# Softmaxes head by head on ScalarE and column-tiled weighted sums in a four-layer decoder kernel

## The chip, the cores and the metric

One Trainium2 chip, all 8 cores. Each core takes 4 of the 32 batch elements through the whole decoder and needs nothing from the others. The metric is the device time of the slowest core in microseconds, from one launch.

## The reference

Four layers, each of a self-attention, a cross-attention to a context of 77 rows and a feed-forward part, on x of 32 x 128 tokens x 128 features, all in fp32. After each part, x = layernorm(x + part(x)). The diff touches four of the twelve parts, all of them softmax attentions with 16 heads:

```python
# l0x and l2x: heads of 8 (128 features / 16), queries from x, keys and values from the context
scores = einsum('bhtd,bhsd->bhts', q, k) / sqrt(8)      # l0x adds a mask, l2x adds a bias in_fside (16 x 128 x 77)
out = einsum('bhts,bhsd->bthd', softmax(scores), v).reshape(B, T, 128) @ Wp + bp
# l1a: heads of 64 (1024 features), windows of 32 on x itself, 128 keys with a band mask
# l1x: heads of 64, 77 context keys, output times tanh(gate)
attn = softmax(einsum('bqhd,bkhd->bhqk', q * 64 ** -0.5, k))
out = einsum('bhqk,bkhd->bqhd', attn, v).reshape(B, T, 1024) @ w_out
```

The other eight: l0a (quantized self-attention), l0f and l2f (mixtures of experts), l1f and l3f (ternary feed-forward), l2a and l3a (linear attentions; l3a shares the code of l1a and l1x with kind "linear"), l3x (two more linear attentions).

## The kernel before

**Stages and lanes.** Each of the twelve parts is a stage, named as above. A stage works on two lanes (suffix 0 and 1 in the order lists; l1f, l3x and l3f have four), and lane p takes the batch elements p and p + 2 of the core's four. Here such an element is called a unit. Each lane has its own four PSUM banks, `bank[p][0]` to `bank[p][3]`.

**Order.** Every engine runs one fixed program. A stage gives each engine a generator per lane, whose `yield`s cut it into steps, and the table ORDER has for each engine a list of lane names with repeat counts, which says whose step comes next. So the order of the work of two lanes and of neighbouring stages on an engine is fixed by these lists, and the engines meet by semaphores.

**Heads of 8** (`small_head_attention`, l0x and l2x). GpSimd spreads the keys into a block form (L530), so that one matmul gives the scores of six heads (L600; chunks of 6, 6 and 4 heads). l2x adds its bias on VectorE (L731). VectorE takes the maximum of each head (L736) and subtracts it (L738), ScalarE takes the exponential of the whole chunk (L700), and VectorE sums each head (L744), inverts (L746) and spreads the reciprocals (L748). TensorE transposes the 16 heads in four groups (L613), ScalarE copies them out (L707), and 16 matmuls accumulate into one bank (L629): the values lie in a tile `v` in which each head has 128 columns, zero but for its own 8, so each matmul adds its 8 output rows and zeros for the others. The reciprocals are transposed (L624), copied (L714) and multiplied in on VectorE (L753). The output projection is L650.

**Heads of 64** (`wide_head_attention`; l1a, l1x and l3a). Projections for queries, keys and values (L1105, L1115, L1125), copied by ScalarE (L1238, L1244, L1249) and VectorE (L1324). Scores in l1a and l3a: 64 rows per head, two heads of a pair in the two halves of the array's rows (L1146), and in l1a a band matmul (L1151). In l1x two heads per matmul (L1135). For the soft kinds VectorE takes maxima (L1342) and subtracts (L1344), ScalarE exponentiates (L1262), TensorE transposes (L1164), ScalarE copies out (L1268). The weighted sum of a head (L1176) has the turned weights as weights of the array and the values with a column of ones (65 columns) as moving side, so that column 64 is the softmax's sum. VectorE inverts it (L1358) and multiplies (L1360), TensorE transposes the result (L1184, 8 per unit), ScalarE copies it to oT (L1277), and L1194 makes the output from it.

## Time and profile before

| | us |
|---|---|
| median of 3 runs | 564.7 |
| lowest and highest run | 544.13 and 565.91 |
| the profiled execution's own time | 547.53 |
| its span on the slowest core (core 1) | 545.7 |
| TensorE (PE) busy | 442.2 |
| VectorE (DVE) busy | 379.2 |
| ScalarE (ACT) busy | 191.7 |
| GpSimd (POOL) busy | 116.0 |

PE is TensorE's matmuls and PEld its weight loads, which overlap. The span is from the first to the last instruction of one core; the time of the execution is 1.8 us longer. Matmuls are pipelined and each fp32 matmul leaves two records, so a single record's duration (about 275 ns) is not what it costs; the length of a group in the chain divided by its records is.

### The profile page before, as it was taken

The page shows a single profiled execution, that of the slowest core. Times are in us where ns is not written, and L with a number is a line of the kernel's source. Part 1 is how long each engine was busy: PE and PEld are TensorE (multiplying, and loading weights), DVE is VectorE, ACT ScalarE, POOL GpSimd, SP SyncE. Part 2 cuts the span into 40 slices and gives each one's busy share as a digit, 9 for nine tenths or more (in the row PEclk, how much of TensorE's full clock was granted, in tenths as well). Part 3 has the DMA queues.
Part 4 walks back from the last instruction along what each step waited for, and adds up shares of the span by engine and source line. Part 5 has one row for each costly group of instructions (what it writes and reads, how often), then busy time and mean ns, then how long its engine had stood idle before and what let it go on. Part 6 is the DMA issues. An engine that isn't in the chain of part 4 may idle for free.

```text
span 545.7 us, 8454 instructions; the slowest of 8 cores (531.7 to 545.7 us)
## 1 busy us (share of the span) xinstructions
PE 442.2 (81%) x3000; PEld 368.8 (68%) x3000; DVE 379.2 (69%) x1140; ACT 191.7 (35%) x440; POOL 116.0 (21%) x139
## 2 busy tenths in 40 slices
PE   3268798979999999999248889899999997877633
PEld 2146586867987879989136568778978896666411
DVE  3979767765666527577876489664663667798897
ACT  2233325425535345455131245462211213211321
POOL 5052011120025121031271412100000001225311
PEclk9579976979999999998655689999999999787855
DMA  7500300000004000200070001600400130000000
GB/s 189 192 0 1 85 4 1 1 2 1 1 0 155 2 2 1 73 0 2 0 207 18 0 2 21 211 2 1 154 2 1 38 111 2 1 1 0 2 0 20
DMA packets 10128, 20.55 MB, mean 38 GB/s; under 512 B 2502, under 2 KB 6278, under 8 KB 9574
## 3 DMA queue, kind: packets, MB, share of 16 engines
q1 hardware_dynamic: 10086, 20.01, 12.9%
q8 instruction: 24, 0.39, 0.3%
q14 instruction: 18, 0.15, 0.1%
HBM read 19.75 MB, written 0.26 MB: 37 GB/s over the span
## 4 chain that ended last, share of the span: by engine, by line
PE 57%; DVE 18%; issue 11%; ACT 6%; DMA 3%; POOL 2%; SPq 1%; POOLq 0%; DVEq 0%; ACTq 0%; PEldq 0%; PEld 0%
PE bank L1176 7%; PE bank L1105 4%; PE bank L1125 4%; PE bank L1115 4%; PE bank L1194 4%; PE bank L863 3%; PE bank L1146 3%; PE bank L1164 3%; PE bank L629 3%; PE bank L600 3%; DMA l2f_w_l2f_w<-in_l2f_w 2%; PE bank L851 2%; PE bank L852 2%; PE bank L1937 2%; PE bank L1184 2%
## 5 line engine op out<-in xcount | busy, mean ns | idle before, releaser
L945 DVE TENSOR_TENSOR l2f_h<-l2f_sg,bank 128x256 f32<-128x256 f32 x32 | 12.9, 418 | 14.8 <-ACT l2f_sg L896 14.5
L896 ACT ACTIVATE l2f_sg<-bank 128x256 f32<-128x256 f32 x32 | 11.8, 383 | 25.8 <-PE bank L852 25.8
L1937 PE MATMUL bank<-l3x_w_l3x_wo,l3x_lt 128*128 128x128 f32 x128 | 19.6, 318 | 0.5 <-DVE l3x_lt L2000 0.2
L1937 PEld LDWEIGHTS bank<-l3x_w_l3x_wo,l3x_lt 128*128 128x128 f32 x128 | 18.8, 232 | 1.2 <-POOL l3x_lt L2000 0.8
L851 PE MATMUL bank<-l2f_xT,l2f_w_l2f_w 128*128 128x256 f32 x64 | 19.4, 384 | 0.1
L863 PEld LDWEIGHTS bank<-l2f_w_l2f_w,l2f_h 128*128 128x128 f32 x128 | 17.6, 191 | 2.7 <-DVE l2f_h L945 1.3
L863 PE MATMUL bank<-l2f_w_l2f_w,l2f_h 128*128 128x128 f32 x128 | 18.8, 279 | 0.3 <-DVE l2f_h L945 0.2
L1348 DVE TENSOR_TENSOR l3a_w<-bank,w_const 128x512 f32<-128x512 f32 x16 | 10.2, 683 | 12.7 <-PE bank L1146 12.7
L852 PE MATMUL bank<-l2f_xT,l2f_w_l2f_w 128*128 128x256 f32 x64 | 19.0, 379 | 0.0
L629 PE MATMUL bank<-l0x_eT,l0x_v 96*128 96x128 f32 x128 | 17.8, 290 | 0.9 <-ACT l0x_eT L707 0.9
L629 PEld LDWEIGHTS bank<-l0x_eT,l0x_v 96*128 96x128 f32 x128 | 16.9, 207 | 1.4 <-issue 1.4
L629 PE MATMUL bank<-l2x_eT,l2x_v 96*128 96x128 f32 x128 | 16.0, 275 | 0.0
L1594 POOL TENSOR_TENSOR l1x_n_rstd<-l1x_n_ve,w_const 128x1 f32<-128x1 f32 x8 | 4.5, 568 | 52.0 <-DVE l1x_n_ve L1578 52.0
L629 PEld LDWEIGHTS bank<-l2x_eT,l2x_v 96*128 96x128 f32 x128 | 15.3, 192 | 0.1
L1594 POOL TENSOR_TENSOR l1f_n_rstd<-l1f_n_ve,w_const 128x1 f32<-128x1 f32 x12 | 8.3, 694 | 31.6 <-DVE l1f_n_ve L1578 31.6
L1262 ACT ACTIVATE l1a_e<-l1a_e 128x512 f32<-128x512 f32 x16 | 9.6, 629 | 15.0 <-DVE l1a_e L1344 15.0
L1176 PE MATMUL bank<-l1a_v,l1a_w 128*128 128x65 f32 x128 | 14.8, 274 | 0.1
L1176 PEld LDWEIGHTS bank<-l1a_v,l1a_w 128*128 128x128 f32 x128 | 14.6, 192 | 0.3 <-ACT l1a_w L1268 0.3
L1176 PE MATMUL bank<-l3a_v,l3a_w 128*128 128x65 f32 x128 | 14.8, 274 | 0.0
L1176 PE MATMUL bank<-l1x_v,l1x_w 96*128 96x65 f32 x128 | 14.8, 273 | 0.0
L1342 DVE TENSOR_REDUCE l1a_top<-bank 128x4 f32<-128x512 f32 x16 | 10.9, 684 | 5.4 <-PE bank L1151 5.4
L1176 PEld LDWEIGHTS bank<-l3a_v,l3a_w 128*128 128x128 f32 x128 | 14.6, 192 | 0.0
(529 smaller groups left out, 1309.7 us busy)
## 6 DMA issues: line engine op xcount, KB each, us to landing
l2x_fb<-in_fside SPq DMA_DIRECT2D x4, 616.0 KB, 9.1
l2f_w_l2f_w<-in_l2f_w SPq DMA_DIRECT2D x1, 2048.0 KB, 11.1
w_l1a_qkv<-in_l1a_qkv SPq DMA_DIRECT2D x1, 1536.0 KB, 9.6
l1x_w_l1x_wkv<-in_l1x_wkv SPq DMA_DIRECT2D x1, 1024.0 KB, 8.3
l2f_w_l2f_w<-in_l2f_w SPq DMA_DIRECT2D x1, 1024.0 KB, 13.2
l3x_w_l3x_wo<-in_l3x_wo SPq DMA_DIRECT2D x2, 512.0 KB, 4.6
l1f_w_l1f_wide<-in_l1f_wide SPq DMA_DIRECT2D x1, 960.0 KB, 5.9
w_l1a_out<-in_l1a_out SPq DMA_DIRECT2D x1, 512.0 KB, 11.2
```

Of the source, the lines that this page charges most:

```text
L600: last = pe.matmul(out, q[:, p, :], kspread[:, p, h0:h1, :], start=True, stop=not masked)
L629: last = pe.matmul(bank[p][PV][:, 0:T], v[:, p, h * D:(h + 1) * D], eT[:, p, h, :], start=(h == 0), stop=(h == HEADS - 1))
L851: pe.matmul(pg(c, p)[0:m, :], wg, res.xT[:, p, :], start=True, stop=True)
L852: pe.matmul(pu(c, p)[0:m, :], wu, res.xT[:, p, :], start=True, stop=True).then_inc(hidden_done[p], 1)
L863: last = pe.matmul(ybank(y, p)[:, b * D:(b + 1) * D], h[:, p, c % buffers, b * T:(b + 1) * T], w, start=(k == 0 and b == 0), stop=(k == le ...
L1105: last = pe.matmul(bank[p][Q[half]][:, (c % 4) * T:(c % 4 + 1) * T], wq[:, c * 128:(c + 1) * 128], xT[:, p, :], start=True, stop=True)
L1115: last = pe.matmul(bank[p][KB[half]][:, (c % 4) * K:(c % 4 + 1) * K], wk[:, c * 128:(c + 1) * 128], src, start=True, stop=True)
L1125: pe.matmul(bank[p][V[half]][0:K, :], src, wv[:, half * 512:(half + 1) * 512], start=True, stop=True).then_inc(v_done, 1)
L1146: last[a] = pe.matmul(bank[p][2 * half + a][:, at * K:(at + 1) * K], whole[rows, p, f, :], padded[rows, p, f, :], start=(at == 0), stop=(k ...
L1176: last = pe.matmul(bank[p][OB[c]][:, (h - h0) * (HD + 1):(h - h0 + 1) * (HD + 1)], w[:, p, place[h], :], v[:, p, h, :], start=True, stop=True)
L1194: last = pe.matmul(bank[p][Y][:, 0:D], oT[:, c, :], wo[:, c, :], start=(c == 0), stop=(c == 7 and not bias_row))
L1937: last = pe.matmul(self.area(t, 0), self.lt[:, t, r * T:(r + 1) * T], self.wo[:, r, :], start=(r == 0), stop=(r == self.R - 1))
```

## The change

1. Softmax. VectorE computes the negated maximum only. ScalarE takes each head by itself, straight from PSUM (l2x: from SBUF, where the bias was added): `exp(score + bias)` with the negated maximum as per-partition bias, and keeps the head's sum with `accum_out`. The subtractions and, for heads of 8, the sum on VectorE go.
2. Heads of 8. The transposing groups take heads c, 4 + c, 8 + c, 12 + c; the weighted sums are 32 columns wide, head 4i + c goes to output partitions 32i to 32i + 31, and the four c accumulate. The tile `v` has 32 + 8 columns a head in place of 128 + 8.
3. Heads of 64, soft kinds. The values (64 columns) are now the array's weights and the turned weights move (128 columns); the two heads of a pair go to output partitions 0 to 63 and 64 to 127, so the output comes out already transposed, in two banks (PV). The reciprocals of the sums are spread over the now free query tile by GpSimd, transposed by TensorE into banks RT, copied to oT by ScalarE, and VectorE multiplies the output in PSUM with them. oT has a buffer per lane. l3a keeps the old way.
4. The fills of `v`, and the semaphores for it, go in l1a and shrink elsewhere. The four order lists are new as wholes.

The diff, cut:

```diff
 ORDER = {
     "tensor": """
-        l0a0*2 l0a1 l0a0 l0x0 l0a1*2 l0a0*2 l0x0 l0a1 l0x0 l0a1 l0x1 l0x0 l0x1 l0x0*4 l0x1 l0x0*5 l0x1*2 l0x0
+        l0a0 l0a1 l0a0 l0x0 l0a1 l0x1 l0a0 l0a1 l0a0*2 l0x0 l0a1 l0x0 l0a1 l0x1 l0a1 l0x0*3 l0x1 l0x0 l0x1
...
 def small_head_attention(core, name, bq, bk, bv, bp, masked, biased):
-    v = st.sb("v", [KP, LANES, HEADS * (D + hd)])
+    v = st.sb("v", [KP, LANES, HEADS * (TILE + hd)])        # TILE = 32
...
-                    last = pe.transpose(bank[p][c][0:S2, j * T:(j + 1) * T], e[:, p, 4 * c + j, :], core.ident)
+                    last = pe.transpose(bank[p][c][0:S2, j * T:(j + 1) * T], e[:, p, 4 * j + c, :], core.ident)
...
-                for h in range(4 * c, 4 * c + 4):
-                    last = pe.matmul(bank[p][PV][:, 0:T], v[:, p, h * D:(h + 1) * D], eT[:, p, h, :],
-                                     start=(h == 0), stop=(h == HEADS - 1))
+                for i in range(4):
+                    at = (4 * i + c) * (TILE + hd) - c * hd
+                    last = pe.matmul(bank[p][PV][TILE * i:TILE * (i + 1), 0:T], v[:, p, at:at + TILE], eT[:, p, 4 * c + i, :],
+                                     start=(c == 0), stop=(c == 3))
...
-                act.wait_ge(shifted, count(t, 3, c))
-                act.activation(e[:, p, h0:h1, :], e[:, p, h0:h1, :], ACT.Exp).then_inc(exped, 1)
+                act.wait_ge(top_ready, count(t, 3, c))
+                for h in range(h0, h1):
+                    src = e[:, p, h, :] if biased else bank[p][SCORE_BANK[c]][:, (h - h0) * S2:(h - h0 + 1) * S2]
+                    last = act.activation(e[:, p, h, :], src, ACT.Exp, bias=top[:, p, h:h + 1],
+                                          accum_out=sums[:, p, h:h + 1])
+                last.then_inc(exped, 1)
...
-                dve.tensor_reduce(top[:, p, h0:h1], src, AX.X, ALU.max).then_inc(top_ready, 1)
-                dve.wait_ge(top_ready, count(u, 3, c))
-                dve.tensor_tensor(e[:, p, h0:h1, :], src, top[:, p, h0:h1].unsqueeze(2).to_broadcast([P, h1 - h0, S2]),
-                                  ALU.subtract).then_inc(shifted, 1)
+                dve.tensor_reduce(top[:, p, h0:h1], src, AX.X, ALU.max, negate=True).then_inc(top_ready, 1)
...
-            dve.tensor_reduce(sums[:, p, :], e[:, p], AX.X, ALU.add).then_inc(summed, 1)
...
 def wide_head_attention(core, st, wq, wk, wv, wo, kind, norm, bias_row, gate):
     if cross:
-        TURN, Q, KB, V, Y, OT, OB, EB = 0, (0, 2), (1, 0), (2, 1), 1, (1, 2), (1, 2, 0), (0, 1, 2, 0)
+        TURN, Q, KB, V, Y, EB, PV, RT = 0, (0, 2), (1, 0), (2, 1), 1, (0, 1, 2, 0), (2, 0), (1, 1)
     else:
-        TURN, Q, KB, V, Y, OT, OB, EB = 2, (3, 0), (1, 2), (3, 0), 1, (3, 0), (0, 1, 2), (0, 1, 2, 3)
+        TURN, Q, KB, V, Y, EB, PV, RT = 0 if soft else 2, (3, 0), (1, 2), (3, 0), 1, (0, 1, 2, 3), (0, 2), (1, 3)
...
+            if soft:
+                yield
+                pool.wait_ge(inverted, count(t))
+                for k in range(2):
+                    pairs, of = whole[:, p, 4 * k:4 * k + 4, :], rinv[:, p, 8 * k:8 * k + 8]
+                    last = pool.tensor_copy(...)             # 128x512, broadcast along 64
+                last.then_inc(spread, 1)
...
+            for half in range(2):
+                pe.wait_ge(w_ready, count(t, 4, max(2 * half + 1, max(c for c in range(4) if EB[c] == PV[half]))))
+                for h in range(8 * half, 8 * half + 8):
+                    rows, at = slice(HD * (h % 2), HD * (h % 2) + HD), h % 8 // 2
+                    last = pe.matmul(bank[p][PV[half]][rows, at * T:(at + 1) * T], v[:, p, h, :], w[:, p, place[h], :],
+                                     start=True, stop=True)
+                last.then_inc(o_done, 1)
+                if half == 0:
+                    yield
+                    pe.wait_ge(spread, count(t))
+                    for k in range(2):
...
+                        for at in range(4):
+                            last = pe.transpose(bank[p][RT[k]][:, at * T:(at + 1) * T], whole[:, p, 4 * k + at, :], core.ident)
...
+        def normalize_turned(t):
+            dve.wait_ge(exped, count(t, NC, NC - 1))
+            dve.reciprocal(rinv[:, p, :], sums[:, p, :]).then_inc(inverted, 1)
+            for half in range(2):
+                yield
+                dve.wait_ge(rT_ready, count(t, 2, half))
+                dve.wait_ge(o_done, count(t, 2, half))
+                heads = oT[:, p, 4 * half:4 * half + 4, :].rearrange("p c t -> p (c t)")
+                dve.tensor_tensor(heads, bank[p][PV[half]][:, :], heads, ALU.mult).then_inc(oT_ready, 1)
```

## Rows read from the trace of the kernel before

**Rows 1.** Span and mean granted TensorE clock of the profiled core.
```profile
core 1: 545.7 us, clock 0.866
```

**Rows 2.** By stretch: length, busy PE PEld DVE ACT POOL (x), PEclk, DMA share, GB/s.
```profile
38.00:86.00 48.00, 39.50 (x256) 33.38 (x256) 38.52 (x118) 18.64 (x44) 9.21 (x12) 0.92 0.11 26
...
123.00:192.00 69.00, 65.79 (x561) 56.31 (x560) 42.28 (x100) 32.99 (x64) 13.62 (x15) 1.00 0.10 31
192.00:268.00 76.00, 66.50 (x513) 59.52 (x512) 49.29 (x138) 35.20 (x73) 16.38 (x21) 0.94 0.04 14
...
314.00:355.00 41.00, 36.88 (x253) 30.30 (x252) 33.26 (x80) 19.55 (x45) 9.21 (x12) 0.96 0.27 78
...
462.00:527.00 65.00, 45.01 (x249) 35.32 (x249) 55.26 (x190) 16.52 (x60) 20.42 (x20) 0.78 0.00 1
```

**Rows 3.** The chain that ended last, inside l1a: start us, us, what.
```profile
131.74 1.78 PE bank L1115 x16
...
142.54 1.09 PE bank L1146 x16
...
144.17 0.87 PE bank L1184 x8
...
153.98 3.52 PE bank L1176 x32
```

**Rows 4.** The same chain, inside l2x.
```profile
325.30 0.89 PE bank L629 x8
```

**Rows 5.** The same chain, inside l3a.
```profile
407.29 1.99 PE bank L1146 x32
409.28 1.98 PE bank L1115 x16
```

**Rows 6.** VectorE groups by shape: count, then busy us, mean ns, idle before.
```profile
L1344 DVE TENSOR_TENSOR l1a_e<-bank,l1a_top 128x512 f32<-128x512 f32 x16 | 11.1, 691 | 0.6
...
L744 DVE TENSOR_REDUCE l0x_sums<-l0x_e 128x16 f32<-128x1232 f32 x4 | 5.7, 1425 | 0.0
...
L738 DVE TENSOR_TENSOR l0x_e<-bank,l0x_top 128x462 f32<-128x462 f32 x8 | 5.1, 639 | 0.3
L736 DVE TENSOR_REDUCE l0x_top<-bank 128x6 f32<-128x462 f32 x8 | 5.1, 635 | 2.1 <-PE bank L602 2.0
...
L738 DVE TENSOR_TENSOR l0x_e<-bank,l0x_top 128x308 f32<-128x308 f32 x4 | 1.9, 478 | 0.1
```

**Rows 7.** ScalarE groups by shape, same columns.
```profile
L1262 ACT ACTIVATE l1a_e<-l1a_e 128x512 f32<-128x512 f32 x16 | 9.6, 629 | 15.0 <-DVE l1a_e L1344 15.0
...
L700 ACT ACTIVATE l0x_e<-l0x_e 128x462 f32<-128x462 f32 x8 | 4.6, 588 | 7.4 <-DVE l0x_e L738 7.4
...
L1277 ACT ACTIVATE l1a_oT<-bank 128x512 f32<-128x512 f32 x8 | 4.3, 595 | 1.1 <-PE bank L1184 1.1
...
L700 ACT ACTIVATE l0x_e<-l0x_e 128x308 f32<-128x308 f32 x4 | 1.8, 461 | 0.9 <-DVE l0x_e L738 0.9
L1229 ACT ACTIVATE l1a_xT<-bank,w_cols 128x128 f32<-128x128 f32 x4 | 1.8, 460 | 3.0 <-PE bank L1095 3.0
...
L681 ACT ACTIVATE l0x_kT<-bank,w_cols 128x77 f32<-128x77 f32 x4 | 1.3, 322 | 3.7 <-PE bank L587 3.5 <-issue 0.2
...
L681 ACT ACTIVATE l2x_kT<-bank 128x77 f32<-128x77 f32 x4 | 0.9, 224 | 0.0
...
L1289 ACT ACTIVATE l1x_tanh_gate<-w_cols 128x1 f32<-128x1 f32 x1 | 0.2, 208 | 0.0
```

**Rows 8.** ScalarE in order of time, in l0a: start us, us, instruction.
```profile
16.13 0.47 ACT L420 ACTIVATE l0a_q<-bank,w_cols 128x256 f32<-128x256 f32 x1 [3.56 <-PE bank L2325]
16.50 0.47 ACT L421 ACTIVATE l0a_k<-bank,w_cols 128x256 f32<-128x256 f32 x1
```

**Rows 9.** GpSimd groups by shape, columns as in rows 6.
```profile
L530 POOL TENSOR_TENSOR l2x_kspread<-l2x_kT,w_const 128x1232 f32<-128x1232 f32 x4 | 9.0, 2256 | 16.9 <-ACT l2x_kT L681 16.9
...
L1515 POOL TENSOR_SCALAR w_l1f_w<-w_l1f_w 128x512 f32<-128x512 f32 x2 | 1.2, 612 | 0.3 <-issue 0.2
```

## What the change will do to the time

> **What bounds the kernel now.** I read the profiled core's span and granted clock first. Both levels of the clock occur inside it: the mean is 0.866 of the 2.4 GHz level, so part of its work ran at 1.2 GHz [rows 1]. Next come the stretches of the stages. Four of them hold the code that changes: the head-of-8 attentions l0x (38 to 86 us) and l2x (314 to 355), and the head-of-64 soft attentions l1a (123 to 192) and l1x (192 to 268). Each processes four batch elements ("units") per core on two lanes. Divided by four, busy time per unit is, as PE / DVE / ACT: l0x 9.9 / 9.6 / 4.7 of 12.0 us; l1a 16.4 / 10.6 / 8.25 of 17.25; l1x 16.6 / 12.3 / 8.8 of 19.0; l2x 9.2 / 8.3 / 4.9 of 10.25 [rows 2]. TensorE is the fullest engine in all four, at the full clock in l1a and nearly so in l1x and l2x. ScalarE is half idle. The chain of waits says the same: in the stretch of l1a it goes from one TensorE group to the next without a gap worth naming [rows 3]. So an edit there pays what it takes from TensorE, until another engine fills up, and ScalarE is the one that the change loads.
>
> **TensorE: the weighted sums.** In l1a and l1x 16 matmuls per unit (32 records, since an fp32 matmul leaves two) have 128 columns of weights and 65 moving; the group takes 3.52 us, 110 ns a record [rows 3]. In l0x and l2x there are also 16, in four groups of 8 records, 0.89 us each [rows 4]. The new form loads 64 or 32 columns and moves 128, each tile to its own output partitions. No row has column tiles. The nearest is the score matmul of L1146, whose two 64-row halves use the array side by side: 16 records take 1.09 us [rows 3] and 32 take 1.99 [rows 5], so a record costs (1.99 - 1.09)/16 = 56 ns, half of 110, and entering the mode 1.09 - 16 x 0.056 = 0.19 us. Leaving it costs too: the 16 records of L1115 take 1.98 us directly behind L1146 [rows 5] and 1.78 elsewhere [rows 3]. In l1a the next group hides some of it; I take 0.15.
> Wide heads: two groups of 16 records, 2 x (1.09 + 0.15) = 2.5 us against 3.52, so 1.0 us per unit, 4 us per stage. Bounds: 56 ns with nothing for entering or leaving gives 1.7 us per unit saved; no overlap at all (110 ns) saves nothing and loses 0.7.
> Heads of 8: four groups of 8, each 0.19 + 8r + 0.15. Four tiles can at best halve the record again (r = 28 ns, 0.56 us), and at worst do no better than two (r = 56, 0.79 us). I take 40 ns, 0.66 us, 0.23 us less than now; four groups save 0.9 us per unit, 3.7 per stage. With no overlap (110 ns) each would be 0.33 us longer, 1.3 us per unit.
> The eight transposes of the normalized heads (L1184, 0.87 us [rows 3]) become eight of the spread reciprocals: same count, zero.
> The Trainium skill, TensorEngine Tiling (Array Packing), Key Properties and Theoretical Speedup, states both sides: a change of tiling mode drains TensorE, and columns of 64 or fewer give up to 2x, of 32 or fewer up to 4x. L1146 agrees with the 2x and shows the drain, at 0.19 us on the way in; the 4x is shown by no row here. By the drain alone at L1146's price the small heads would save 0.9 us a unit as above; by the full factors without it the sum is the first rival below.
>
> **VectorE: what leaves.** Three subtractions per unit in l0x, l2x and l1x (two of 639 to 641 ns and one of about 478), four of 691 in l1a, and the sum over 1232 columns of 1425 ns in l0x and l2x [rows 6]. Per unit: 3.2 us in l0x and l2x, 1.8 in l1x, 2.8 in l1a; 44 us over the kernel. Negating the maximum is free. The new product of 128x512 out of PSUM is like the 128x512 subtraction (0.69 us, twice, 1.4), in place of three products and three short reciprocals of the same data, which I count as equal [rows 6]. VectorE was never the fullest engine, so none of this counts by itself: the work that hid it is TensorE's.
>
> **ScalarE: what comes.** Now 3 exponentials per unit of 588 and 461 ns (1.63 us), in l1a 4 of 629 (2.5) [rows 7]. Then 16, each with a pointer for its bias and an accumulated sum. Same shape and source with and without a pointer: 322 and 224 ns at 128x77. A 128x128 with two pointers takes 460, so with one 460 - 98 = 362 [rows 7]. Back to back the next instruction starts before the last one ends: at 128x256 with a pointer, starts are 370 ns apart for a duration of 470 [rows 8]. That is 0.10 us of overlap, leaving 0.22 us a head of 77 columns and 0.27 of 128. The accumulated sum is in no row. It can be free, or cost a whole smallest ACTIVATE (208 ns [rows 7]) with the overlap lost too, so the bounds are 0.22 to 0.53 us for 77 columns and 0.27 to 0.58 for 128. I take half of that smallest instruction on top, 0.10, since a small instruction too would overlap its neighbours: 0.32 and 0.37. The softmax of a unit is then 5.1 us (+3.4) and in l1a 5.9 (+3.4); ScalarE per unit is 8.1 in l0x, 11.7 in l1a, 12.2 in l1x, 8.3 in l2x.
> Against TensorE's new loads, 9.0, 15.4, 15.6 and 8.3 us: in l1a and l1x ScalarE stays 3.5 us under, and hidden. In l0x it is 1 us under and in l2x equal. There the cover is thin: what waits behind the 16 exponentials on ScalarE's queue is the other lane's copies of turned weights (L707), for which TensorE's sums wait; and the four transposing groups wait for the last exponential of a unit. The chain inside a lane from first maximum to last exponential goes from about 4.0 us (three maxima and subtractions on VectorE, 3.5 [rows 6], and the last exponential, 0.46 [rows 7]) to 0.63 + 5.1 = 5.7, of which the other lane's TensorE work must hide 1.7.
>
> **GpSimd.** Two copies of 128x512 per unit spread the reciprocals, 1.2 to 1.9 us by L1515 (612 ns for 128x512) and L530 (2256 ns for 1232 columns) [rows 9]. They start after the last exponential, when TensorE still has 16 transposes (1.8 us) and the first half of the sums (1.1) to do: hidden, and at the upper price, should that cover be gone, 1.9 us per unit late for the r transposes. The reciprocals sit ahead of the variance work on the same queue. The fills of the value tile shrink or go; they lie in the stage before, zero.
>
> **Tails.** In l1a and l1x the path behind the last sum is now a short reciprocal and product of the last two heads, eight transposes (0.87 [rows 3]) and two copies (595 ns each, 1.1 us with their overlap [rows 7]), then the output. It becomes one product of 0.69. That is 1.3 us, with the short pair some 1.5, where a unit's end is exposed, which is once per stage: 3 us for both. No DMA moves; SP's queue is not touched. The order lists change on every engine, and their worth can't be priced apart: a list fixes which lane's exponentials stand ahead of which copies, and I count that as the slack per unit above the fullest engine.
>
> **The sum.** l1a -4, l1x -4, tails -3; l0x -3 (of 3.7, the rest lost to ScalarE); l2x, with ScalarE at 8.3 and a slack grown from 1.05 to 1.6 us since two engines are now equally full, 9.9 against 10.25, so -1.5. Together -15.5 from the profiled execution's 547.5 us: 532. That execution is near the lowest of the runs shown (544.1); their median is 564.7, 3% above it, so a median may lie that much above a sum made here, and the upper end of the range takes that in.
>
> **Rivals.**
> Packing at its full factor: no cost of entering, 55 ns a record for two tiles and 28 for four. Wide heads then save 1.76 us a unit, 14 for both stages; small heads save 2.7, but ScalarE with the old slack sets the end (8.1 + 2.1 and 8.3 + 1.05), so -7 and -3.6. With the tails: -28, 520 us. Against it: the 0.19 us of L1146. This is what the skill page above gives. Chance 0.15.
> The small stages give nothing: TensorE and ScalarE are both around 8.3 us, the 1.7 us longer chain in a lane shows, and gaps let TensorE's clock fall, as in l3x, which is 69% busy and stands at 0.78 [rows 2]. l0x 0, l2x +4 (slack 3 us): 547.5 - 11 + 4 = 541. For it: two equally full engines in l2x. Chance 0.27.
> ScalarE becomes the bound, on the other side: 0.53 and 0.58 us a head. The softmax is 8.5 us a unit (9.2 in l1a) and ScalarE per unit 11.5, 15.0, 15.7, 11.7. l0x 13.6 us a unit, +6.4; l2x 13.7, +14; l1a and l1x level with TensorE, 0; tails -3: +17, 565. Its place is L700's loop in l0x and l2x. Between 0.32 and 0.53 the sum goes from -15.5 to +17.5, so it loses from 0.42 us a head on and by over 2% from 0.49. For it: an instruction that reads back a sum has to wait for the one that makes it. Against it: every pair on ScalarE in the trace overlaps. Chance 0.17.
>
> **The numbers.** Forecast 0.41, rivals 0.15, 0.27, 0.17. 2% (about what a measurement of this kernel tells from no change) is 11 us: faster is below 536.5. The forecast's own range is 524 to 540, of which a fifth is above 536.5: faster 0.15 + 0.33 = 0.48. Same is 0.27 and the rest of the forecast and a part of the last rival below its mark, 0.36. Slower 0.16. The range runs from 512 (packing in full with a slack that shrinks in l1x too) to 558 (ScalarE at 0.49).
>
> **What would show it.** In the trace after: sums of L629's kind at 0.55 to 0.8 us for 8 records (0.9 or more means no overlap); exponentials of 128x77 starting 0.32 us apart; l1a 1 us shorter a unit with TensorE still full; l2x at 9.9 us a unit with ScalarE over 80% busy. Wrong if exponentials start 0.45 us or more apart, if TensorE waits for ScalarE's weights in l1a, or if the clock of l0x and l2x falls under 0.85.

## The result, and the profile after

The changed kernel is 1.4% slower: the ratio of its time to the kernel before is 1.014, 95% interval 1.011 to 1.017. That is clear of the noise, but less than the 2% below which the prediction speaks of "same". Its median is 552.0 us (550.87 to 572.92, four runs). The prediction was 532.0 us from the 547.5 of the profiled execution, 2.8% faster; 552.0 lies in its whole range of 512 to 558 and outside the forecast's own 524 to 540. In some executions the cores of one die show a lower granted clock and take longer (so in the 547.5 us one; otherwise the kernel before takes about 544), so ratios compare executions without this, runs with too few of them have no ratio, and a run that is read on some of its cores is read on those of undisturbed clock.

The page of the changed kernel, its first part: busy time of each engine on the slowest core, core 5.

```profile
span 549.1 us, 8866 instructions; the slowest of 8 cores (539.5 to 549.1 us)
PE 425.0 (77%) x3000; PEld 335.6 (61%) x3000; DVE 335.6 (61%) x1056; ACT 251.3 (46%) x900; POOL 118.7 (22%) x153
```

TensorE and VectorE are 17 and 44 us less busy than before, ScalarE 60 us more. By stretches, columns as in [rows 2], here l0x, l1a, l1x, l2x and l3x of the changed kernel:

```profile
33.00:85.00 52.00, 38.84 (x263) 25.95 (x262) 35.20 (x107) 33.41 (x160) 9.42 (x13) 0.82 0.07 24
116.00:196.00 80.00, 67.30 (x576) 53.70 (x575) 30.47 (x74) 47.82 (x177) 27.40 (x33) 0.94 0.07 27
196.00:270.00 74.00, 59.98 (x500) 48.97 (x498) 40.38 (x114) 48.30 (x188) 16.79 (x26) 0.98 0.04 15
317.00:361.00 44.00, 33.85 (x249) 24.24 (x249) 20.39 (x57) 30.62 (x131) 9.47 (x13) 0.83 0.19 73
462.00:527.00 65.00, 45.93 (x266) 36.29 (x266) 53.89 (x194) 18.06 (x67) 18.75 (x20) 0.84 0.00 1
```

No engine is full in any of the four changed stages. TensorE's clock on this core is lower than in [rows 2] in l0x, l1a and l2x (0.82, 0.94 and 0.83 against 0.92, 1.00 and 0.96) and higher in l1x (0.98 against 0.94). What TensorE waits for is in the waits of PE (us in total, times, longest):

```profile
PE bank L615 <- ACT l2x_e L705: 9.9, 4, 2.7
PE bank L615 <- ACT l0x_e L705: 9.0, 3, 3.9
PE bank L1186 <- ACT l1a_e L1314: 7.3, 5, 5.5
PE bank L1186 <- ACT l1x_e L1314: 4.7, 6, 1.4
```

These are the groups that turn (transpose) the exponentials, in all four stages: 31 us of waits for ScalarE. In the heads of 8 they wait for the last exponential of a unit, in the heads of 64 for the last of a chunk. In the kernel before the same waits were, with none listed in l1a and l1x:

```profile
PE bank L613 <- ACT l0x_e L700: 2.4, 2, 1.3
PE bank L613 <- ACT l2x_e L700: 0.8, 1, 0.8
```

(both from core 3). ScalarE in order of time, in l2x of the changed kernel (start us, us, instruction):

```profile
337.33 0.37 ACT L705 ACTIVATE l2x_e<-l2x_e,l2x_top 128x77 f32<-128x77 f32 x1
337.58 0.21 ACT L705 ACTIVATION_READ_ACCUMULATOR l2x_e<-l2x_e,l2x_top 128x1 f32 x1
337.68 0.36 ACT L705 ACTIVATE l2x_e<-l2x_e,l2x_top 128x77 f32<-128x77 f32 x1
337.92 0.20 ACT L705 ACTIVATION_READ_ACCUMULATOR l2x_e<-l2x_e,l2x_top 128x1 f32 x1
338.02 0.35 ACT L705 ACTIVATE l2x_e<-l2x_e,l2x_top 128x77 f32<-128x77 f32 x1
```

The kept sum is an instruction of its own, and exponentials start 0.34 us apart (337.33, 337.68, 338.02). The tiles on TensorE cost less than the prediction took for them. From TensorE in order of time, 16 records of two 64-column tiles (l1a) with the group behind them, and 16 of four 32-column tiles (l2x):

```profile
150.82 1.09 PE L1196 MATMUL bank<-l1a_w,l1a_v 128*64 128x128 f32 x16
151.84 1.09 PE L1208 MATMUL bank<-w_ident,l1a_qT 128*128 128x128 f32 x8
...
346.52 0.65 PE L632 MATMUL bank<-l2x_eT,l2x_v 96*32 96x128 f32 x16
```

The two 64-column tiles take 1.02 us for 16 records, up to the start of the next group: 64 ns each, with entering and leaving in it. 16 records of four tiles last 0.65 us, 41 ns each. [rows 3] has 3.52 us for 32 records, 110 ns each. TensorE's busy time with the sums of the heads of 8 fell from 16.0 and 17.8 us (l2x, l0x) to 6.6 and 6.0.

**Milestones.** Stage lengths overlap, so I compare the four copies of a stage's output (into l0x_y, l1a_y, ...), one per unit. "3 units" is the time from the first copy of a stage to its last, "to l1a" that from the last copy of the stage ahead to the first of l1a. Medians over the cores of the profiled execution, us; a_free is over cores 2 to 5. (Over cores 4 to 7 alone the column before would have 27.5 for three units of l0x, 40.8 for three of l1x, and 534.3 in all.)

| | before | after | a_free | f_noacc | a_dvesum | g_dvesum |
|---|---|---|---|---|---|---|
| start to l0x | 53.0 | 56.5 | 58.0 | 53.8 | 53.5 | 53.5 |
| l0x, 3 units | 28.3 | 22.2 | 22.9 | 18.7 | 19.5 | 19.5 |
| to l1a | 61.5 | 63.1 | 62.3 | 61.5 | 60.5 | 59.5 |
| l1a, 3 units | 42.7 | 48.9 | 42.7 | 39.5 | 47.9 | 41.4 |
| to l1x | 27.7 | 30.6 | 30.7 | 27.7 | 27.6 | 27.6 |
| l1x, 3 units | 41.7 | 40.2 | 39.9 | 37.0 | 37.5 | 37.5 |
| to l2x | 69.7 | 69.5 | 69.5 | 65.6 | 67.3 | 67.1 |
| l2x, 3 units | 19.6 | 20.8 | 20.8 | 18.4 | 17.5 | 17.4 |
| to l3a | 66.7 | 71.1 | 71.1 | 71.1 | 71.1 | 71.1 |
| l3a, 3 units | 40.2 | 36.5 | 36.6 | 36.6 | 36.6 | 36.6 |
| to the end | 83.6 | 83.1 | 83.0 | 83.3 | 83.2 | 83.5 |
| sum | 534.6 | 542.5 | 537.5 | 513.0 | 522.3 | 514.8 |

The changed kernel loses at the first unit of a stage (3.5 us in l0x, 2.9 in l1x), 6.2 us inside l1a, and 1.2 in l2x; it wins 6.1 inside l0x and 1.5 in l1x. The two rows of l3a belong together: a shift of 4 us, not a gain.

### The profile page after: what moved, and what is told of

Its sections match the earlier page's. It is cut to its first block, busy times and chain, and to the rows that moved or that the text cites. A ratio compares the mean times of both kernels' runs of the same rounds, so it can differ in the third digit from the quotient of the medians.

```text
span 549.1 us, 8866 instructions; the slowest of 8 cores (539.5 to 549.1 us)
## 1 busy us (share of the span) xinstructions
PE 425.0 (77%) x3000; PEld 335.6 (61%) x3000; DVE 335.6 (61%) x1056; ACT 251.3 (46%) x900; POOL 118.7 (22%) x153
## 4 chain that ended last, share of the span: by engine, by line
PE 45%; ACT 18%; DVE 15%; issue 12%; POOL 5%; DMA 2%; SPq 1%; DVEq 1%; POOLq 0%; ACTq 0%
ACT l2x_e L705 4%; PE bank L615 4%; ACT l1x_e L1314 4%; PE bank L1139 3%; ACT l1a_e L1314 3%; PE bank L1129 3%; ACT l0x_e L705 3%; PE bank L1241 3%; PE bank L1149 3%; PE bank L2012 3%; PE bank L602 3%; PE bank L865 3%; PE bank L1221 3%; PE bank L1170 2%; DMA w_l1a_out<-in_l1a_out 2%
## 5 line engine op out<-in xcount | busy, mean ns | idle before, releaser
L1314 ACT ACTIVATE l1a_e<-bank,l1a_top 128x128 f32<-128x128 f32 x64 | 22.6, 390 | 12.3 <-DVE l1a_top L1410 12.2
L705 ACT ACTIVATE l0x_e<-bank,l0x_top 128x77 f32<-128x77 f32 x64 | 19.6, 344 | 7.7 <-DVE l0x_top L743 7.7
L898 ACT ACTIVATE l2f_sg<-bank 128x256 f32<-128x256 f32 x32 | 11.4, 384 | 25.3 <-PE bank L854 25.3
L705 ACT ACTIVATE l2x_e<-l2x_e,l2x_top 128x77 f32<-128x77 f32 x64 | 22.0, 349 | 0.5 <-DVE l2x_top L743 0.4
L1314 ACT ACTIVATE l1x_e<-bank,l1x_top 128x77 f32<-128x77 f32 x64 | 19.8, 357 | 5.0 <-DVE l1x_top L1410 4.9
L947 DVE TENSOR_TENSOR l2f_h<-l2f_sg,bank 128x256 f32<-128x256 f32 x32 | 13.0, 416 | 14.7 <-ACT l2f_sg L898 13.8
L615 PE MATMUL bank<-w_ident,l2x_e 128*77 128x128 f32 x64 | 13.6, 395 | 9.9 <-ACT l2x_e L705 9.9
L1410 DVE TENSOR_REDUCE l1a_top<-bank 128x4 f32<-128x512 f32 x16 | 10.4, 685 | 15.6 <-PE bank L1175 9.7
L615 PE MATMUL bank<-w_ident,l0x_e 128*77 128x128 f32 x64 | 12.3, 351 | 9.1 <-ACT l0x_e L705 9.0
L615 PEld LDWEIGHTS bank<-w_ident,l2x_e 128*77 128x77 f32 x64 | 12.2, 231 | 11.2 <-ACT l2x_e L705 11.2
L615 PEld LDWEIGHTS bank<-w_ident,l0x_e 128*77 128x77 f32 x64 | 10.3, 197 | 11.6 <-ACT l0x_e L705 10.6
L1186 PE MATMUL bank<-w_ident,l1a_e 128*128 128x128 f32 x64 | 11.4, 317 | 7.4 <-ACT l1a_e L1314 7.3
L1392 DVE COPY l1a_v<-bank 128x512 f32<-128x512 f32 x8 | 5.5, 691 | 17.8 <-PE bank L1149 17.8
L602 PE MATMUL bank<-l0x_kspread,l0x_q 128*128 128x462 f32 (+1 forms) x24 | 14.8, 708 | 0.8 <-DVE l0x_q L759 0.4
## 6 DMA issues: line engine op xcount, KB each, us to landing
l2f_w_l2f_w<-in_l2f_w SPq DMA_DIRECT2D x1, 1024.0 KB, 10.5
```

Source lines behind the costliest of these rows:

```text
L602: last = pe.matmul(out, q[:, p, :], kspread[:, p, h0:h1, :], start=True, stop=not masked)
L615: last = pe.transpose(bank[p][c][0:S2, j * T:(j + 1) * T], e[:, p, 4 * j + c, :], core.ident)
L705: last = act.activation(e[:, p, h, :], src, ACT.Exp, bias=top[:, p, h:h + 1], accum_out=sums[:, p, h:h + 1])
L1314: last = act.activation(e[:, p, h, :], scores_in(p, c)[:, h - h0, :], ACT.Exp, bias=top[:, p, h:h + 1], accum_out=sums[:, p, h:h + 1])
```

## The experiments

The expectations speak of theories; each says in its own words what the letter means there.

**1. The 5.5 us wait in l1a.** The chain of waits of the changed kernel inside l1a (start us, us, what):

```profile
146.58 0.08 SPq L2433
...
146.82 0.69 POOL w_l3f_wu L1583
...
150.13 1.16 POOL l1a_qT L1103 x2
...
153.50 2.10 POOL l1x_kT L1085
155.59 3.45 POOL l1x_w L1086
159.04 1.76 POOL l1x_v L1087
...
160.99 0.70 DVE l1a_top L1410
161.69 0.02 issue
161.72 2.91 ACT l1a_e L1314 x16
...
164.67 0.47 PE bank L1186
```

GpSimd stands 10.5 us at the word that opens l1x, until the last work of l0f (on ScalarE and VectorE) releases its room. Then it fills l1x's tiles, and VectorE, which has l1x's first words in its list ahead of l1a's next maxima, waits for the fills. A word is one entry of an order list. a_gate moves two words, a_free four more:

```diff
 "scalar"   (a_gate, a_free)
-   ... l0f0 l1a1*3 l1a0*3 l1a1 l1a0 l1a1 l0f1 l1a1 ...
+   ... l0f0 l0f1 l1a1*3 l1a0*3 l1a1 l1a0 l1a1*2 ...
 "gpsimd"   (a_gate, a_free)
-   ... ternary*2 l1x1 ternary l1a1 ternary*3 l1a1 ternary l1a0 l1x0 ternary ...
+   ... ternary*3 l1a1 ternary*3 l1a1 ternary l1a0 l1x0 l1x1 ternary ...
 "vector"   (a_free only: drains of l0f0, l0f1 earlier; first words of l1x0, l1x1 behind l1a's)
-   ... l1a0*7 l1a1*3 l1a0 l1a1*3 l1a0*2 l0f1 l1a0 l1a1 l0f0 ... l1a0*3 l1x0 ... l1a0*3 l1x1 l1a1*5 l1x0 ...
+   ... l1a0*7 l0f0 l0f1 l1a1*3 l1a0 l1a1*3 ... l1a0*3 l1a1*5 l1x0 l1x1 l1x0 ...
```

a_gate:

> The changed kernel with two words of its order lists moved: on ScalarE the last step of l0f1 (its drain, which releases l0f's memory) stands directly behind that of l0f0, and on GpSimd the step of l1x1 that waits for that release stands behind the copies that spread l1a's reciprocals. Theory 1, that l1a's loss is the release wait on GpSimd's queue with the spreads behind it (a 10.5 us wait in the trace after): 538 to 542 us, l1a's stretch back under 72 us. Theory 2, that ScalarE's 32 instructions a unit set the end: l1a stays above 78 us and the time at 549 to 552.

Measured 551.3 us, ratio 1.012 [1.007, 1.017], l1a's three units 48.6: no effect, although GpSimd's 10.5 us wait is gone. The time is the one that theory 2 gave, but not for its reason, as a_free shows. VectorE still waits for the fills (core 0):

```profile
DVE l1a_top L1410 <- POOL l1x_v L1087: 5.6, 1, 5.6
```

a_free:

> The same, and also the drains of l0f earlier on ScalarE and VectorE and GpSimd's gate for l1x1 behind the reciprocals' copies, so that neither the release of l0f nor the fills stand ahead of l1a's work. Theory 1b: l1a's stretch 66 to 70 us, the time 537 to 541. If the release wait alone does nothing, as the kernel with only that edit showed: equal to the kernel with the moved waits within 2 us. Rival: unchanged, 549 to 552.

l1a's three units went from 48.9 to 42.7 us, as before the change, and that wait is gone. a_free's times were 544.8 to 554.3 us, above theory 1b's 537 to 541, and it has no ratio; the sum of the milestones is 5.0 us under the changed kernel and still 2.9 over the kernel before. (f_nospread, in 5 below, takes the same times in these stages and has the ratio 1.003, 1.1 points under the changed kernel.) (a_fill, the VectorE words of l1x alone, gave 45.1.) So the order lists cost about 6 us in one place. That is not the whole loss: what remains must cancel 15 us of predicted gain.

**2. One part alone, in the kernel before.** b_tiles8 puts the column tiles of 32 into l0x and l2x, b_both8 the softmax by head too, both with the old order lists.

```diff
-                    last = pe.matmul(bank[p][PV][:, 0:T], v[:, p, h * D:(h + 1) * D], eT[:, p, h, :], ...)
+                    last = pe.matmul(bank[p][PV][TILE * i:TILE * (i + 1), 0:T], v[:, p, at:at + TILE], eT[:, p, 4 * c + i, :], ...)
 (b_both8, besides)
-                act.activation(e[:, p, h0:h1, :], e[:, p, h0:h1, :], ACT.Exp).then_inc(exped, 1)
+                for h in range(h0, h1):
+                    last = act.activation(e[:, p, h, :], src, ACT.Exp, bias=top[:, p, h:h + 1], accum_out=sums[:, p, h:h + 1])
```

> The kernel before, order lists and softmax kept, with only the column tiles of 32 in l0x and l2x. The sums there fell from 16.0 and 17.8 us of TensorE's busy time to 6.6 and 6.0 in the changed kernel. If TensorE bounds these stages: 10 us off each, less what VectorE (8.3 of 10.25 us a unit in l2x) allows: 530 to 536 us. If the gain is hidden behind VectorE and the fixed order: 541 to 544.

> The kernel before with column tiles and the per-head softmax on ScalarE in l0x and l2x only, old order lists. Theory 2: 8 us or more slower than the kernel with the tiles alone, and slower than before (546 to 552 us). If the per-head softmax is hidden there: within 3 us of the tiles alone.

b_tiles8: 547.6 us, ratio 1.005 [1.001, 1.008]. TensorE's busy time with the sums fell from 17.8 and 16.0 us to 8.4 and 5.8 (slowest cores), and nothing came of it: the time is even above the 541 to 544 expected should the gain be hidden. b_both8: 570.3 us, 1.045 [1.039, 1.052]; three units of l0x 36.9 us against b_tiles8's 25.2, of l2x 27.2 against 20.7, and TensorE waits 13.1 and 11.4 us for the exponentials. The changed kernel, with the same code in these stages and its new lists, has 22.2 and 20.8. So with the old lists the softmax by head, kept sums included, costs 4 points in these two stages alone, and the new lists take back most of it. This pair does not tell the exponentials from their sums; 6 and 7 below do.

**3. Where the tiles' gain went.** Windows of 6 us around the last output of l2x, columns as in [rows 2]. The kernel before (core 3, last output 342.2), then b_tiles8 (core 0, 343.1):

```profile
330.00:336.00 6.00, 5.04 (x44) 4.65 (x43) 5.08 (x14) 4.39 (x10) 0.67 (x2) 1.00 0.92 388
336.00:342.00 6.00, 5.80 (x49) 5.26 (x48) 3.98 (x11) 1.50 (x4) 1.69 (x4) 1.00 0.24 101
342.00:348.00 6.00, 5.28 (x31) 4.39 (x30) 3.05 (x15) 5.70 (x9) 0.55 (x1) 1.00 0.01 4
```

```profile
331.00:337.00 6.00, 3.91 (x54) 2.96 (x53) 5.60 (x13) 4.83 (x11) 0.08 (x1) 1.00 0.92 360
337.00:343.00 6.00, 3.08 (x43) 1.94 (x42) 3.87 (x11) 1.52 (x5) 2.27 (x5) 0.98 0.40 131
343.00:349.00 6.00, 5.79 (x19) 4.97 (x20) 2.27 (x10) 4.11 (x8) 0.55 (x1) 0.50 0.01 3
```

TensorE's freed time turned into gaps (3.9 and 3.1 of 6 us busy), and the next stage's dense work began at the lower clock: 66.7 us from l2x's last output to l3a's first became 69.8. In the 6 us behind the last output all eight cores of the kernel before were granted 1.00, and all eight of b_tiles8 0.50 to 0.68. b_tiles8_twice issues each turning of the exponentials twice, useless work to fill the gaps:

```diff
+                for j in range(4):
+                    last = pe.transpose(bank[p][c][0:S2, j * T:(j + 1) * T], e[:, p, 4 * j + c, :], core.ident)
```

> b_tiles8 (the kernel before with column tiles of 32 in l0x and l2x) with each transpose of the weights issued twice, so that TensorE gets back as useless work about what the tiles took from it (16 transposes a unit, 0.127 us each by b_tiles8's busy time: 2.0 us). b_tiles8: 25.2 us for three units of l0x, 20.7 for three of l2x, 69.8 from l2x's last output to l3a's first, where before has 66.7; TensorE's granted clock is 0.50 in the 6 us behind l2x and 1.00 there in before. Theory C (the freed time became thinly filled stretches, after which the clock is at its lower level for the next dense work): the clock behind l2x is back at 0.9 or more, l2x to l3a 66.7 to 68, three units of l2x 20 to 22, total within 2 us of b_tiles8's, ratio to before 1.00 to 1.01. Rival V (TensorE's work still sets the pace of these stages): three units of l0x and of l2x each 5 to 6 us longer, total 8 to 12 us over b_tiles8, ratio 1.02 or more.

549.5 us, ratio 1.015 [1.011, 1.020]. In the same three windows (core 0, last output 346.6, then core 1, 355.5):

```profile
333.00:339.00 6.00, 4.82 (x55) 4.39 (x54) 5.76 (x13) 3.80 (x9) 0.00 (x0) 1.00 0.95 373
339.00:345.00 6.00, 5.02 (x75) 3.90 (x73) 3.66 (x11) 2.90 (x7) 2.16 (x5) 1.00 0.35 146
345.00:351.00 6.00, 4.35 (x26) 3.45 (x26) 2.72 (x12) 4.40 (x8) 0.75 (x2) 1.00 0.00 0
```

```profile
344.00:350.00 6.00, 4.82 (x65) 4.02 (x63) 4.06 (x12) 4.14 (x9) 1.81 (x4) 1.00 0.85 358
350.00:356.00 6.00, 4.08 (x50) 3.06 (x48) 3.55 (x11) 1.92 (x7) 0.55 (x1) 0.84 0.01 3
356.00:362.00 6.00, 6.00 (x23) 5.05 (x24) 2.33 (x11) 4.28 (x6) 0.55 (x1) 0.60 0.01 3
```

The clock behind l2x is back at 1.00 on cores 0, 3 and 6 only; the other five have 0.55 to 0.57 in the 6 us behind their last output, though TensorE was about as busy before it. What tells the two kinds of cores apart is not shown. They price the clock: the way from l2x to l3a is 66.9 to 67.0 us on the three, as good as the 66.7 of the kernel before, and 68.5 to 68.6 on the five, so the lower clock costs 1.6 us there, about half of b_tiles8's 3.1. But three units of l0x take 29.3 against 25.2 and of l2x 22.3 against 20.7: the added TensorE work costs more than the clock gives back, and 1.015 fits neither theory. So a lower clock behind the gaps is seen on every core of b_tiles8, and it explains a small part of the missing gain.

Leaving out nearly all of VectorE's sum (its reduction reads one column a head, so its sums are wrong) was tried on b_tiles8:

> The kernel before with the column tiles of 32, and VectorE's sum over 77 columns of each head cut to its first column (the sum is left out of the computation), 1.2 us less on VectorE per unit of l0x and l2x. Theory V (with the tiles VectorE's chain sets the end of these stages): 4 to 5 us less in each of them than with the tiles alone, 538 us. Theory C (the tiles' gain goes back because TensorE, less busy, gets the lower clock, and its other matmuls take longer): less than 2 us in each, 544 to 547.

It has no ratio. On cores 2 to 5 three units of l2x take 18.2 us (b_tiles8 20.7) and the way to l3a 67.8 (69.8), but l0x 27.0 (25.2): inconclusive. b_nosum leaves the same sum out of the kernel before. It was expected to gain nothing if TensorE bounds these stages, and 4 us in each if VectorE's chain does. It has no ratio either; on cores 6 and 7, the only ones to be read, three units of l0x take 29.1 us and of l2x 19.3 (before 28.3 and 19.6), so nothing came of it.

**4. The softmax by head against that by chunk.** a_chunk_all is the changed kernel with subtraction, exponential by chunk and VectorE's sum in all four stages; f_chunkw is a_free with this in the heads of 64 only. The edit, in l1a and l1x:

```diff
-                for h in range(h0, h1):
-                    last = act.activation(e[:, p, h, :], scores_in(p, c)[:, h - h0, :], ACT.Exp, bias=top[:, p, h:h + 1], accum_out=sums[:, p, h:h + 1])
+                act.activation(e[:, p, h0:h1, :], e[:, p, h0:h1, :], ACT.Exp).then_inc(exped, 1)
```

> The changed kernel with the softmax undone in all four stages: VectorE subtracts and sums, ScalarE takes whole chunks; column tiles, spread reciprocals and the new order lists stay. Theory 2 (ScalarE per head is what costs): 530 to 536 us. Theory 1 (order and release wait): ScalarE reaches its drain of l0f sooner, so part of l1a comes back, but l0x and l2x gain at most 2 us each: 540 to 545. If VectorE, which gets back 44 us and the sums of the wide heads, becomes late: 548 or more.

> The changed kernel with l1a freed of its two hold-ups (as in a_free), and in the heads of 64 the softmax by chunk as in the kernel before (subtraction and sum on VectorE, one exponential per chunk); heads of 8 keep the new form. Measured between first outputs (the copies into l1a_y and so on, medians of the cores): a_free has 42.7 us for three units of l1a, 30.7 from the last of l1a to the first of l1x, 39.9 for three units of l1x, and 537.5 us in all on its undisturbed cores; before has 42.7, 27.7, 41.7 and 534.6. Theory L (ScalarE's run of 16 exponentials stretches the path inside a unit): 42.7, then 27.5 to 28, then 39 to 39.5, about 533.5 in all, ratio to before 0.99 to 1.00. Rival S (what costs is the detour over GpSimd's spreads and the new lists): 30.5 and 39.9 stay, ratio 1.005 to 1.01.

a_chunk_all: 550.7 us, ratio 1.009 [1.005, 1.012], so theory 2's 530 to 536 did not come, and the last case (VectorE late, 548 or more) did. TensorE's waits for exponentials fell from 31 to 9 us (core 3), but in the four stages it waits for VectorE 21 us in place of 8, for instance:

```profile
PE bank L626 <- DVE l2x_rinv L751: 4.0, 2, 2.9
PE bank L626 <- DVE l0x_rinv L751: 3.7, 3, 2.0
PE bank L602 <- DVE l2x_q L760: 3.6, 3, 2.4
```

VectorE is busy 392 us here against 336 in the changed kernel. So undoing the whole softmax moves the loss from ScalarE to VectorE; the new lists stay, and how much of this is theirs is not shown.

f_chunkw: 537.4 us, ratio 0.992 [0.989, 0.994], the first that beats the kernel before: l1a's three units 42.9, to l1x 27.6, three units of l1x 39.1, as theory L had it; its 527.5 us in all was below the 533.5 expected, and why is not shown.

**5. The spread on GpSimd.** f_nospread is a_free with the two copies of 128x512 cut to one of 8 columns, so its normalization is wrong.

```diff
-                for k in range(2):
-                    pairs, of = whole[:, p, 4 * k:4 * k + 4, :], rinv[:, p, 8 * k:8 * k + 8]
-                    last = pool.tensor_copy(...)
+                last = pool.tensor_copy(whole[:, p, 0, 0:8], rinv[:, p, 0:8])
```

> a_free with GpSimd's two spreading copies of 128x512 per unit in l1a and l1x cut to one copy of 8 columns (the turned reciprocals are then not the right ones); all waits stay. Prediction's step 'hidden' (and theory L): under 1 us in l1a and l1x together. Rival S (the spread is on the path into the output's division): the first unit of l1a and each unit of l1x come 1.2 us sooner, 4 to 8 us in all, with 30.7 us from l1a's last output to l1x's first falling to 29 or less.

544.1 us, ratio 1.003 [1.000, 1.006]; 42.6, 30.6 and 39.9 us in l1a, to l1x and in l1x against a_free's 42.7, 30.7 and 39.9. The spread is hidden.

**6. The price of the kept sum.** f_noacc is a_free with everything by head as it is, only without `accum_out`; the sums are set to one, so the division is in effect left out.

```diff
-                    last = act.activation(e[:, p, h, :], src, ACT.Exp, bias=top[:, p, h:h + 1], accum_out=sums[:, p, h:h + 1])
+                    last = act.activation(e[:, p, h, :], src, ACT.Exp, bias=top[:, p, h:h + 1])
...
+            dve.tensor_scalar(sums[:, p, :], top[:, p, :], 0.0, 1.0, ALU.mult, ALU.add).then_inc(summed, 1)
```

> a_free with every exponential still per head and with its bias pointer, but without the accumulated sum (the sums are set to one by a short VectorE instruction, so the division is left out in effect). It prices the sum alone. Theory L: starts of neighbouring exponentials go from 0.30 to 0.34 us apart to 0.22 to 0.25, TensorE's wait for the exponentials in l2x (10.5 us in a_free) falls to under 6, three units of l2x go from 20.8 us to 18 to 19, and the whole is 5 to 8 us under a_free (537.5 on undisturbed cores), below the kernel before. Rival: the accumulation is free and the pointer or the fixed cost of a small instruction sets the spacing: spacing and time stay within 1 us of a_free.

515.6 us, ratio 0.953 [0.946, 0.960]. Six exponentials of l2x in order of time on ScalarE (core 3):

```profile
279.57 1.59 ACT L705 ACTIVATE l2x_e<-l2x_e,l2x_top 128x77 f32<-128x77 f32 x6
```

With 0.354 for the last one, (1.59 - 0.354)/5 = 0.247 us apart against 0.343 with the sum: the read costs 0.096 us. There are 16 heads x 4 units x 4 stages = 256, 24.6 us by this price, and the milestones' sum fell by 24.5 (537.5 to 513.0). That the two agree so closely is partly luck: against f_nospread, which has a_free's times in these stages and ran beside f_noacc, the milestones' sum falls by 23.0 (536.0) and the time by 28.5 us (544.1). It is far more than the 5 to 8 us that theory L expected. TensorE's waits for exponentials, same core:

```profile
PE bank L615 <- ACT l2x_e L705: 5.1, 4, 1.7
PE bank L615 <- ACT l0x_e L705: 4.7, 3, 2.5
PE bank L1188 <- ACT l1a_e L1316: 1.2, 3, 0.5
PE bank L1188 <- ACT l1x_e L1316: 0.8, 3, 0.4
```

11.8 us against 27.7 in a_free (10.4, 9.0, 3.6, 4.7; core 5): 16 us less, so about a third of the gain comes by other ways than these waits. The agreement of 24.6 and 24.5 is over the whole: within three units, whose 48 reads are 4.6 us, l0x fell by 4.2, l1a by 3.2, l1x by 2.9, l2x by 2.4, and the rest is at the first units.

**7. The sum on VectorE.** a_dvesum is the changed kernel with the kept sum alone undone (no `accum_out`, and one reduction on VectorE for the 16 heads of a unit); g_dvesum the same on a_free; g_dvesum8_chunkw has the heads of 64 by chunk; g_dvesum_wide_tiles has the sums of the heads of 8 with 128 columns, as before the change.

```diff
-                                          accum_out=sums[:, p, h:h + 1])
...
             dve.wait_ge(exped, count(t, NC, NC - 1))
+            dve.tensor_reduce(sums[:, p, :], e[:, p], AX.X, ALU.add).then_inc(summed, 1)
+            dve.wait_ge(summed, count(t))
             dve.reciprocal(rinv[:, p, :], sums[:, p, :]).then_inc(inverted, 1)
```

> a_free with every exponential per head with its bias pointer but no accumulated sum; VectorE sums the finished exponentials of a unit in one instruction (128 rows of 1232, 1425 ns in the kernel before; 1.6 times as many in l1a, about 2.3 us), then the reciprocal. f_noacc, which leaves the sums out altogether, stood at 513.0 us between milestones against 537.5 for a_free: 24.5 us, and 256 heads by the 0.096 us that the reading of a sum adds to their spacing (0.343 against 0.247) are 24.6. Theory A (each read of a sum lies at full length on the path, VectorE has room): three units of l0x, l1a, l1x, l2x within 1 us of f_noacc's 18.7, 39.5, 37.0, 18.4, total 516 to 520, ratio 0.95 to 0.965. Rival V (VectorE's sum stands between the last exponential and the output's division, as in the kernel before): what the reads cost comes back as 1.4 to 2.3 us a unit, total 530 to 537, ratio 0.98 to 0.995.

> g_dvesum in the heads of 8, and in the heads of 64 the softmax by chunk (f_chunkw). It tells apart whether exponentials by head without the sum are better or worse than by chunk where TensorE has the most work. f_chunkw has 27.6 us from l1a to l1x and 39.1 for three units of l1x, 42.9 for three of l1a; f_noacc 27.7, 37.0 and 39.5. Theory A: l1a 42.9, then 27.6, then 39.1, and with the small heads of f_noacc (53.8 to l0x, 18.7, 65.6 to l2x, 18.4) about 519 to 521 in all, ratio 0.96 to 0.97, so 2 to 5 us above g_dvesum. Rival V: small heads as in f_chunkw (56.2, 21.6, 68.8, 20.8), 527 in all, ratio 0.985 to 0.995.

> The changed kernel itself with one thing undone: the exponentials by head keep no sum, VectorE sums a unit's finished exponentials in one instruction. Order lists as changed. Theory A (the reading of the sums is what the change loses by): about 20 to 24 us under the changed kernel, ratio to before 0.96 to 0.98, and l1a's three units still longer than the 41.4 us of g_dvesum since the fills stay ahead of VectorE's maxima. Rival (a fall this large needs l1a's lists freed too): ratio 0.985 or more.

> g_dvesum with the sums of the heads of 8 as in the kernel before (128 columns of weights, 16 heads accumulating in one place; TensorE busy with them 17.8 and 16.0 us there against 6.0 and 6.6 in column tiles). With the price of the sums gone from ScalarE, what are the tiles of 32 worth? Theory W (TensorE is nearly the fullest engine in l0x and l2x again): three units of l0x from 19.5 to 25 to 27 us and of l2x from 17.4 to 20 to 22, total 9 to 12 us over g_dvesum, ratio 0.98. Rival C (what the tiles free goes into stretches with little work and a lower clock, as in b_tiles8, which gained nothing): within 3 us of g_dvesum, ratio 0.96 to 0.97.

| | median us | ratio to before |
|---|---|---|
| a_dvesum | 525.8 | 0.967 [0.960, 0.974] |
| g_dvesum | 523.0 | 0.962 [0.956, 0.969] |
| g_dvesum8_chunkw | 526.2 | 0.969 [0.963, 0.975] |
| g_dvesum_wide_tiles | 522.8 | 0.962 [0.957, 0.966] |

VectorE's groups in g_dvesum (core 3), columns as in [rows 6]:

```profile
L1419 DVE TENSOR_REDUCE l1a_sums<-l1a_e 128x16 f32<-128x2048 f32 x4 | 9.1, 2277 | 0.0
L1419 DVE TENSOR_REDUCE l1x_sums<-l1x_e 128x16 f32<-128x1232 f32 x4 | 5.7, 1432 | 2.3 <-ACT l1x_e L1316 2.3
L747 DVE TENSOR_REDUCE l2x_sums<-l2x_e 128x16 f32<-128x1232 f32 x4 | 5.7, 1428 | 0.9 <-ACT l2x_e L705 0.9
L747 DVE TENSOR_REDUCE l0x_sums<-l0x_e 128x16 f32<-128x1232 f32 x4 | 5.7, 1424 | 0.0
```

26 us of VectorE time in place of 24.6 on ScalarE, and the kernel is 26 us faster than with the sums on ScalarE (1.014 less 0.967, of 544 us): on VectorE they are nearly hidden (milestones of g_dvesum 514.8, of f_noacc, without any sum, 513.0). It does not follow that VectorE's relief is worth nothing. a_dvesum and a_chunk_all have the same lists, tiles and sums on VectorE; the one has the exponentials by head, the other VectorE's subtractions and the exponentials by chunk. They are 4.2 points apart (0.967 and 1.009). Under the freed lists, and in the heads of 64 alone, the same difference is 0.7 points with overlapping intervals (g_dvesum and g_dvesum8_chunkw; three units of l1a 41.4 against 42.9 us, of l1x 37.5 against 39.1). The freed lists bring l1a from 47.9 to 41.4 us for three units (a_dvesum to g_dvesum), of which the whole keeps less than the intervals can separate. g_dvesum_wide_tiles stands on g_dvesum: with their own kernel around them too, the tiles of 32 are worth nothing measurable, though TensorE is busy 16.3 us with l2x's sums instead of 7.3 (milestones 20.2 against 19.5 us for three units of l0x and 18.2 against 17.4 for three of l2x, but 81.2 against 83.5 at the end). Theory W's 25 to 27 and 20 to 22 did not come.

## Why the prediction was wrong, step by step

- **The price of an exponential by head: right.** 0.32 us for 77 columns was 0.343 in l2x and 0.30 in l0x, and of it the 0.10 for the kept sum, chosen between nothing and a whole instruction, measured 0.096. The pointer form without it is 0.247 apart, for which 0.22 was taken. (The softmax of a unit with 77 columns then grows by 3.5 us, 5.1 less 1.63, where the prediction has 3.4; this changes nothing.)
- **What hides it: the step that failed.** The prediction took the longer softmax on ScalarE as hidden behind TensorE. It compared ScalarE's busy time per unit with TensorE's ("in l1a and l1x ScalarE stays 3.5 us under, and hidden") and asked of the longer chain inside a lane only in the small stages, 1.7 us to be hidden by the other lane. The trace has 31 us of TensorE waiting for exponentials, 12 of them in l1a and l1x, with ScalarE busy 60 to 70% of these stretches (some 4 of the 12 go with the fills: l1a's 7.3 is 3.6 in a_free). The reading of the sums alone costs 23 to 28 us (f_noacc), and moving it to VectorE wins back 4.7 points, 26 us (a_dvesum). The prediction entered the whole longer softmax with nothing in l1a and l1x and with some 3 us in l0x and l2x (0.7 and 2.2 of their 3.7). That a_dvesum's 3.3% lies so near the forecast's 2.8% is luck: the tiles give nothing of it in the heads of 8.
- **VectorE: right for its sum, open for its subtractions.** That none of it "counts by itself" holds for the sum, which is nearly free on VectorE (g_dvesum against f_noacc). With the new lists, a_dvesum against a_chunk_all has 4.2 points for VectorE's subtractions and chunks against exponentials by head, and TensorE's waits for VectorE in these stages are 21 us in a_chunk_all.
- **The wide tiles: price on the safe side, worth open.** 1.24 us for 16 records was taken, 1.02 came. No run undid them alone. What l1a and l1x gain beside them once the reads are gone is 1.3 and 4.2 us over three units (42.7 to 41.4, 41.7 to 37.5), to which the softmax and the lists contribute too.
- **The tiles of 32: price too high, worth wrong.** 8 records in 0.66 us was taken; 16 in one group took 0.65, and 8 alone in l2x 0.43. The 7.4 us that TensorE should save in l0x and l2x were entered with 4.5; its busy time with these sums fell by 9.4 and 11.8. b_tiles8 gave +0.5% instead, and g_dvesum_wide_tiles no difference: a TensorE that is busy 80 to 90% with a turn-taking list did not set the pace of these stages, and a small part of the gain went to the clock.
- **GpSimd's spread hidden: right** (f_nospread). That the fills "lie in the stage before, zero" failed: VectorE's list has l1x's first words, which wait for l1x's fills, ahead of l1a's next maxima, and GpSimd's comes to the fills late; l1a's three units are 6.2 us longer for it, until a_free.
- **The lists, "can't be priced":** with the softmax by head they were worth 14.7 us in three units of l0x and 6.4 in l2x (b_both8 against the changed kernel). The prediction put the same slack on both and so missed both their use and their flaw.
- **The rivals.** "ScalarE becomes the bound" named the right engine and the right sign, and its condition (0.42 us a head) was not met: the loss came at 0.30 to 0.34, with no stage in which ScalarE is full, through waits for the end of its run of exponentials. "The small stages give nothing" was true of the tiles. Packing at its full factor (55 and 28 ns a record) was nearer to the measured 64 and 41 ns than the forecast (78 and 83, entry and end included), and gave no 520 us.
- Of the signs named under "wrong if", two came: on core 5 the clock of l0x and l2x fell below 0.85 (0.82, 0.83; in l2x on that core alone), and TensorE waited for ScalarE's exponentials in l1a. Of those for "right", l2x has ScalarE 70% busy and not over 80, and 11.0 us a unit and not 9.9.

The Trainium skill, TensorEngine Tiling (Array Packing), Key Properties, says that a change of tiling mode drains TensorE. Against the 56 ns a record that the prediction worked out from [rows 3, 5], the 64 ns of a group of 16 would leave 0.13 us for it, an estimate, since those rows have row tiles and not column tiles.

## What to carry to other kernels

A producer's run of small instructions that a consumer waits for as a whole is to be priced at its length, not at its engine's busy share: ask when the last of them ends, and what the consumer still has to do then. Splitting one instruction into 16 pays only if what each carries is cheap; here the sum of each head was an instruction more, and one reduction on an engine with room did the same for 2 us in 515. And take each part of a change back alone: this one held a 3.3% gain and a loss of 4.7 points.

## What the runs showed of the hardware that I had not expected

- `accum_out` on ScalarE is a second instruction, ACTIVATION_READ_ACCUMULATOR, 190 to 240 ns long in the trace, and adds 0.096 us to the spacing of l2x's 77-column exponentials.
- With a pointer for its bias a 128x77 exponential lasts 0.354 us and its neighbours start 0.247 apart. The Trainium skill, ScalarE: Activation LUTs, What ACT_TABLE_LOAD costs, gives 280 ns and 0.833 ns a column, less an overlap of 93 ns: by estimate 0.344 and 0.251, and the trace agrees.
- fp32 matmuls of 32 columns in four tiles of the array run 41 ns a record where 128 columns take 110: 16 records in 0.65 us [rows 3, 4].
- In b_tiles8 the 6 us behind l2x were granted 0.50 of the full clock (1.2 of 2.4 GHz) on core 0, after TensorE had been idle for about 5 of 12 us. With those gaps partly filled by useless transposes (b_tiles8_twice, idle 2 of 12 us there) the same stretch was granted 1.00, but only on three of the eight cores.
